# VectorE's comparisons and maxima, cut into pieces and put between the additions to a running block

**Trace summary.** One profiled execution on the slowest core, in us unless ns is written; L12 is line 12 of the kernel. 1 busy time (PEld: TensorE's weight loads), 2 busy tenths in 40 slices (PEclk: granted clock), 3 DMA queues, 4 the chain that ended last, 5 costly groups with the idle time before them and its releaser, 6 DMA issues. The chain is left out here.

```text
span 10413.2 us, 150976 instructions
## 1 busy us (share of the span) xinstructions
PE 6053.8 (58%) x40475; PEld 5007.7 (48%) x40476; DVE 5979.9 (57%) x14207; ACT 2206.3 (21%) x4178; POOL 5111.1 (49%) x5010
## 2 busy tenths in 40 slices
PE   2999487333334444456633336767776487677754
PEld 1677476111112444456433336646665485466644
DVE  6333998777776544420244443367777524677756
ACT  0222000555553000000000000233333003333320
POOL 0677850777701777700077770037776000577750
PEclk6555555555555655578855558856666797566667
DMA  4000243222321222244411111474444106544431
GB/s 141 17 16 15 67 148 108 69 69 71 78 66 48 77 76 76 71 110 118 147 51 51 51 51 21 191 269 123 124 123 105 20 18 273 213 123 124 123 86 20
DMA packets 775787, 976.42 MB, mean 94 GB/s; under 512 B 230819, under 2 KB 589788, under 8 KB 749508
## 3 DMA queue, kind: packets, MB, share of 16 engines
q0 software_dynamic: 186880, 336.04, 12.6%
q1 hardware_dynamic: 290422, 415.17, 11.7%
q10 hardware_dynamic: 298318, 223.32, 7.3%
HBM read 639.97 MB, written 329.94 MB: 93 GB/s over the span
## 5 line engine op out<-in xcount | busy, mean ns | idle before, releaser
L1345 POOL DMA_INDIRECT att_ring<-kv_rows,rec_d x1664 | 1720.2, 1034 | 1966.5 <-issue 1152.1
L1791 PE MATMUL sum_o<-sum_ring,sum_hot 128*128 128x129 f32 (+1 forms) x3328 | 776.8, 427 | 1260.9 <-DVE sum_ring L1734 692.9
L1791 PEld LDWEIGHTS sum_o<-sum_ring,sum_hot 128*128 128x128 f32 x3328 | 723.1, 329 | 1295.4 <-issue 1295.4
L1665 POOL DMA_INDIRECT sum_ring<-rows,rec_d x832 | 797.2, 958 | 985.7 <-ACTq L1653 720.2
L823 POOL DMA_INDIRECT rec_s_dram<-scat_s_stage,scat_s_slots x806 | 931.0, 1155 | 560.2 <-DMA scat_s_slots<-slot_s 323.7
L1665 POOL DMA_INDIRECT sum_ring<-in_x,rec_s x832 | 814.4, 979 | 765.1 <-POOLq L73 499.7
L1487 PE MATMUL att_o<-att_ring,att_hot 128*128 128x144 f32 x3328 | 809.9, 432 | 376.6 <-DVE acc L1388 376.6
L1487 PEld LDWEIGHTS att_o<-att_ring,att_hot 128*128 128x128 f32 x3328 | 753.1, 315 | 412.2 <-issue 228.4
L823 POOL DMA_INDIRECT rec_d_dram<-scat_d_stage,scat_d_slots x806 | 784.9, 974 | 259.1 <-issue 238.7
L1475 PE MATMUL att_q<-att_q_parts,att_hot_t 128*128 x4992 | 671.9, 263 | 232.5 <-issue 158.0
L1388 DVE TENSOR_TENSOR acc<-acc,att_o 128x144 f32 x1664 | 505.4, 304 | 344.5 <-issue 114.3
(11 more groups left out here) (498 smaller groups left out, 12178.3 us busy)
## 6 DMA issues: line engine op xcount, KB each, us to landing
kv_rows<-expkv_out SPq DMA_DIRECT2D x200, 1024.0 KB, 11.2
blocks<-acc ACTq DMA_DIRECT2D x135, 512.0 KB, 3.3
att_row<-row_d SPq DMA_DIRECT2D x208, 256.0 KB
acc<-dst_key ACTq DMA_DIRECT2D x62, 832.0 KB, 6.1
sum_block<-blocks SPq DMA_DIRECT2D x650, 64.0 KB
sum_block<-blocks ACTq DMA_DIRECT2D x600, 64.0 KB
sum_row<-row_s SPq DMA_DIRECT2D x104, 256.0 KB
att_ring<-kv_rows,rec_d POOLq DMA_INDIRECT x1664
```

The costliest lines, as they stand in the source:

```text
L1345: pool.indirect_dma_start(ring[:, g % U, c, 0:2 * D], None, table, bass.IndirectOffsetOnAxis(ap=records[:, at, field:field + 1].bitcast(U3 ...
L1665: pool.indirect_dma_start(ring[:, k, c, 0:D], None, table, bass.IndirectOffsetOnAxis(ap=records[:, at, field:field + 1].bitcast(U32), axis ...
L1791: mm = nc.tensor.matmul(sums(k, c), hot[:, k, c, :], ring[:, k, c, :], start=True, stop=True)
```

**Timings so far.**

| what | value |
|---|---|
| measured time, median of 3 (lowest to highest) | 10406.96 us (10405.72 to 10413.65) |
| profiled execution, its own time | 10415.01 us |
| its span | 10413.2 us |
| granted TensorE clock, mean of the span | 0.618 of full speed |
| additions of `merge` (L906), first and last start | 1831.9 and 3253.3 us |
| maxima (L948), first and last start | 1840.5 and 3341.1 us |
| busy from 2000 to 2400 us | PE 140.53, VectorE 287.60, ScalarE 222.29, GpSimd 304.15 us |
| granted clock from 2000 to 2400 us | 0.50 |

**Reference program.**

```
row_max = segment_max(lrelu, rows, N)                 # first layer: the maxima
ex = exp(lrelu - row_max[rows]); coefs = ex / segment_sum(ex, rows, N)[rows]
x = layernorm(x + relu(segment_sum(coefs[:, None] * x[cols], rows, N)))
msg = (dinv[row] * dinv[col])[:, None] * h[row]       # second layer, twice
out = segment_sum(msg, col, N) + b                    # = dinv * (blocks summed with dinv * h)
x = layernorm(x + relu(...))                          # then a relational and an attention layer
```

**Change tried.** The two comparisons over 8 chunks or windows become 8 comparisons of 128 columns each. The columns of the second set of windows and the maxima of the group before are issued piece by piece between the additions of the first set; the columns of the next first set and the one-hot columns of the next group between the additions of the second set. An addition waits for the last one in front of itself instead of behind it. TensorE signals a set of windows at its first four products too, and VectorE begins on that signal. In the last seven steps, which have no additions, the pieces follow one another.

```diff
--- before.py
+++ after.py
@@ -858,7 +858,7 @@
         gap = ph.sb("gap", [P, WG, P], BF16)
         col_s, col_d = ph.sb("col_s", [P, P]), ph.sb("col_d", [P, P])
         ps_w = ph.ps("w", [P, 2, 512])
-        s_hs, s_hd, s_blk = ([ph.sem(f"{n}{k}") for k in range(2)] for n in ("hs", "hd", "blk"))
+        s_hs, s_hd, s_half, s_blk = ([ph.sem(f"{n}{k}") for k in range(2)] for n in ("hs", "hd", "half", "blk"))
         s_wr = [ph.sem(f"wr{r}") for r in range(4)]
         s_col, s_gap, s_run = ph.sem("col"), ph.sem("gap"), ph.sem("run")
         hot = ph.sb("hot", [P, 2, GC, P], BF16)
@@ -886,26 +886,50 @@
         @block.vector
         def _(dve):
             def one_hot(g, k, n):
-                if later(n):
-                    dve.wait_ge(s_miss[k], n)
-                nc.vector.tensor_tensor(hot[:, k], over(S.iota_row[:], GC), wide(fields[:, bass.ds(g * GC, GC), 1], P),
-                                        ALU.is_equal).then_inc(s_hot[k], 1)
+                def part(c):
+                    if c == 0 and later(n):
+                        dve.wait_ge(s_miss[k], n)
+                    op = nc.vector.tensor_scalar(hot[:, k, c, :], S.iota_row[:], fields[:, bass.ds(g * GC + c, 1), 1], None, ALU.is_equal)
+                    if c == GC - 1:
+                        op.then_inc(s_hot[k], 1)
+                return part
 
             def hot_dst(w, u, m):
-                if later(m):
-                    dve.wait_ge(s_blk[u], m)
-                nc.vector.tensor_tensor(hot_d[:, u], over(col_d[:], WG), wide(S.win_d[:, bass.ds(w * WG, WG)], P),
-                                        ALU.is_equal).then_inc(s_hd[u], 1)
-
-            def merge(w, u, m, r, i):
-                dve.wait_ge(s_blk[u], m + 1)
+                def part(j):
+                    if j == 0 and later(m):
+                        dve.wait_ge(s_blk[u], m)
+                    op = nc.vector.tensor_scalar(hot_d[:, u, j, :], col_d[:], S.win_d[:, bass.ds(w * WG + j, 1)], None, ALU.is_equal)
+                    if j == WG - 1:
+                        op.then_inc(s_hd[u], 1)
+                return part
+
+            def maxima(g, k, tiles):
+                def part(c):
+                    if c or later(g):
+                        dve.wait_ge(s_up, g * GC + c)
+                    mx = S.mx[:, bass.ds(tiles[c], 1), 0]
+                    nc.vector.tensor_tensor(mx, mx, top[:, k, c:c + 1], ALU.max).then_inc(s_up, 1)
+                return part
+
+            def merge(w, u, m, r, i, between):
+                dve.wait_ge(s_half[u], m + 1)
                 if later(i):
                     dve.wait_ge(s_wr[r], i * 16)
                 for j in range(WG):
+                    if j == WG // 2:
+                        dve.wait_ge(s_blk[u], m + 1)
+                    if j or later(w):
+                        dve.wait_ge(s_run, w * WG + j)
                     kept = run[r][:, j - 1, :] if j else run[r - 1][:, WG - 1, :]
                     nc.vector.scalar_tensor_tensor(out=run[r][:, j, :], in0=kept, scalar=S.win_m[:, bass.ds(w * WG + j, 1)],
                                                    in1=ps_w[:, j // 4, (j % 4) * P:(j % 4 + 1) * P], op0=ALU.mult, op1=ALU.add).then_inc(s_run, 1)
-                    dve.wait_ge(s_run, w * WG + j + 1)
+                    for part in between:
+                        part(j)
+
+            def plain(parts):
+                for part in parts:
+                    for j in range(WG):
+                        part(j)
 
             ch = Chain(dve, s_split)
             nc.vector.memset(S.mx[:], -BIG)
@@ -918,7 +942,7 @@
             nc.vector.memset(col_d[:, TILE + 1:P], float(4 * N_PAD))
             nc.vector.memset(col_d[:, SPARE:SPARE + 1], float(4 * N_PAD)).then_inc(s_col, 1)
             dve.wait_ge(s_col, 2)
-            hot_dst(0, 0, 0)
+            plain([hot_dst(0, 0, 0)])
 
             ch.link(nc.vector.tensor_copy(S.score_of[:], fields[:, :, 2:3]))
             ch.link(nc.vector.tensor_copy(part[:, :, 0:1], S.score_of[:]))
@@ -926,29 +950,31 @@
             ch.link(nc.vector.tensor_copy(part[:, :, 1:2], rest[:]))
             ch.link(nc.vector.tensor_tensor(rest[:], rest[:], part[:, :, 1:2], ALU.subtract))
             ch.link(nc.vector.tensor_copy(part[:, :, 2:3], rest[:]))
-            one_hot(0, 0, 0)
+            plain([one_hot(0, 0, 0)])
 
             def step(i, first, last, build):
-                tiles = load_tiles(nc, mybir.EngineType.DVE, tile_of, i * 2, 2 * GC)
+                if first:
+                    tiles = [None] * GC + load_tiles(nc, mybir.EngineType.DVE, tile_of, 0, GC)
+                else:
+                    tiles = load_tiles(nc, mybir.EngineType.DVE, tile_of, i * 2 - 1, 2 * GC)
                 for k in range(2):
                     g = i * 2 + k
-                    if not (last and k):
-                        one_hot(g + 1, 1 - k, i + k)
+                    ahead = [] if last and k else [one_hot(g + 1, 1 - k, i + k)]
+                    behind = [] if first and not k else [maxima(g - 1, 1 - k, tiles[k * GC:(k + 1) * GC])]
                     if build:
-                        for u in range(2):
-                            hot_dst(g * 2 + u + 1, 1 - u, g + u)
-                            merge(g * 2 + u, u, g, k * 2 + u, i)
+                        merge(g * 2, 0, g, k * 2, i, [hot_dst(g * 2 + 1, 1, g)] + behind)
+                        merge(g * 2 + 1, 1, g, k * 2 + 1, i, [hot_dst(g * 2 + 2, 0, g + 1)] + ahead)
+                    else:
+                        plain(ahead + behind)
 
                     dve.wait_ge(s_full[k], i + 1)
                     nc.vector.tensor_reduce(top[:, k], ps_m[:, k, :].rearrange("p (c e) -> p c e", e=P), AX_X,
                                             ALU.max).then_inc(s_read[k], 1)
                     dve.wait_ge(s_read[k], i + 1)
-                    for c in range(GC):
-                        mx = S.mx[:, bass.ds(tiles[k * GC + c], 1), 0]
-                        nc.vector.tensor_tensor(mx, mx, top[:, k, c:c + 1], ALU.max).then_inc(s_up, 1)
-                        dve.wait_ge(s_up, g * GC + c + 1)
 
             steps(dve, step)
+            plain([maxima(2 * IT - 1, 1, load_tiles(nc, mybir.EngineType.DVE, tile_of, 2 * IT - 1, GC))])
+            dve.wait_ge(s_up, NCH)
 
         @block.scalar
         def _(act):
@@ -1013,6 +1039,8 @@
                     for j in range(4):
                         mm = nc.tensor.matmul(ps_w[:, h, j * P:(j + 1) * P], hot_s[:, u, h * 4 + j, :], hot_d[:, u, h * 4 + j, :],
                                               start=True, stop=True)
+                    if h == 0:
+                        mm.then_inc(s_half[u], 1)
                 mm.then_inc(s_blk[u], 1)
 
             def step(i, first, last, build):
```

**Estimate beforehand.** ScalarE's chain after the late one-hot columns, then VectorE's longer runs, set a half step: 6.4 + 4.6 + 0.9 + 5.6 = 17.5 us against 15.8. Taking 1.5 us more for 90 halves gave 10,545 us, 8 in 10 between 10,430 and 10,690.

**Effect.** Run time went up by 1.3%.

The changed kernel takes 10547.99 us (median of 4, 10538.0 to 10553.79) against 10406.34 for the kernel before, measured beside it: ratio 1.0134, 95% interval 1.0116 to 1.0151, slower by 1.3%. The prediction was 10,545.

What follows compares the result with a forecast made beforehand.

Steps and rivals of the forecast that it cites:

- ScalarE's order: After the one-hot columns: mask, copy of score parts, 8 source gaps, Relu, before PE sums the next windows; 5.4 us.
- The sum of the prediction: A half step of the stretch with additions: 6.4 + 4.6 + 0.9 + 5.6 = 17.5 us, against 15.8 before.
- ScalarE's chain, the first products, signals: Before a half's first addition: 5.4 us from mask to Relu, four matmuls of 0.61 us and signals, some 6.4 us.
- first set of additions with destination pieces and maxima: First run of a half step: eight additions with fillers between them, 8 x 0.58 = 4.6 us.
- the second set's wait for products: Between the two runs: destination columns end with the run before, so the second run waits another 0.9 us.
- second set with destination and one-hot pieces: Second run of a half step: eight additions with pieces between them, 8 x 0.70 = 5.6 us.
- an allowance for overlap: Pieces may overlap better than estimated, so 1.5 us more was taken for each of 90 halves, 138 us.
- One reading of the kernel before: VectorE's half step before the change was said to hold two large comparisons, beside additions, the reduction and maxima.
- The strongest way to the other side: Pieces slip wholly into the gaps, additions keep 0.49 us: half step 15.1 us, about 10,345 us; faster given 0.1.

**Why the prediction was right.**

**The main cause: the one-hot columns are done too late for the fixed order of ScalarE and TensorE.** The change puts them between the additions of the second set of windows. They are complete only when that set ends, and only then can ScalarE begin its mask, its copy, the eight gaps and the Relu, on which the products of the next set depend. In the changed kernel VectorE waits 5.3 to 5.5 us for those products ahead of the first set of a half, where the kernel before waited for products once in the whole stretch (4.1 us). With only the places of the one-hot columns and of the maxima exchanged, all pieces kept, that wait was gone and the kernel took 10194.43 us: 2.2% less than the kernel before, where the change as it stands took 1.3% more. So the exchange alone is worth 3.6% of the time, some 365 us, and decides the sign. It moves the maxima too, but from 2000 to 3100 us nothing there waited for a maximum except two other maxima, for 0.3 us in all. And in the kernel before, moving the uncut one-hot columns alone behind the additions cost 1.1%, with nothing cut or interleaved.

The trace names it in the list of what the instructions on the block products waited for (us, times). The kernel before, the changed kernel, and then the one with the places exchanged:

```profile
  PE scat_d_w L1014: 4.1, 1
```

```profile
  PE scat_d_w L1040: 562.6, 179
```

```profile
  PE scat_d_w L1040: 68.4, 88
```

562.6 us over 90 halves are 6.3 us a half; with the places exchanged 0.8 are left, nearly all of it the wait of the second set.

The prediction named ScalarE's order alone. TensorE's order holds the products nearly as long: the transposes and sums for the maxima, which need the copy and the mask, stand ahead of them and take 3.4 us (2402.59 to 2405.97). The products start at 2406.01, 0.04 us after the last of these sums and 0.15 us after the Relu's end (2405.86); in all 58 halves from 2000 to 3000 us it is at most 0.06 us after the sums and 0.14 to 0.15 after the Relu. The sum of the prediction didn't need this second path, since the two end together. But an earlier Relu alone would find TensorE still busy with those sums; this wasn't tried.

**The terms of the sum.** The prediction took a half step of 17.5 us as four terms, and the trace of the changed kernel has 17.47 for one half (17.35 on average):

| term | predicted, us | measured, us |
|---|---|---|
| from the end of the second set to the next first addition: ScalarE's chain, the first products, signals | 6.4 | 6.60 (2417.73 to 2424.33) |
| first set of additions with destination pieces and maxima, then the second set's wait for products | 4.6 + 0.9 | 5.67 (2406.86 to 2412.53) |
| second set with destination and one-hot pieces | 5.6 | 5.20 (2412.53 to 2417.73) |
| more than before, a half, after an allowance for overlap | 1.5 | 1.56 (140.2 / 90) |

The second set was 0.4 us dearer in the sum than on the chip: an addition holds the engine for 0.26 us instead of the estimated 0.28, and a piece for 0.195 instead of 0.21 (starts at 2412.53, 2412.79, 2412.99, 2413.18). The other two terms were 0.2 us too small each, and the errors nearly cancel. The last step was a choice: the sum stood 1.7 us above the 15.8 of before, and 1.5 was taken, since pieces "may overlap better". (90 halves of 1.5 us make 135 us, not the 138 that the prediction wrote.) So the mechanism and the size of its terms were right, while a forecast within 3 us of the measured time is luck. One reading of the kernel before was wrong without bearing on the sum: a half has three large comparisons, not two.

**The strongest way to the other side**, a half step of 15.1 us and a time of 10,345 us, needed the additions to a running block to stay 0.49 us apart with all pieces inside the gaps. In the changed kernel they went to 0.56 to 0.67 us in the first set and 0.65 in the second: a gap of 0.15 us can't hold a piece of 0.195, let alone two. With 0.65 the second set takes 5.2 us where eight additions took 3.9. The time can fall below that of the kernel before, as the exchange shows, but by ending the wait for the products and not by pieces that fit into the gaps.

**The price of the pieces.** A piece seems to pay a fixed cost that the large comparison paid once. With the comparisons of the kernel before cut and left in place, eight pieces took 1.57 us against 1.14, that is 0.43 us over seven more instructions, an estimated 0.061 us each, and the kernel became 1.3% slower. The estimate takes the price of a column as unchanged, though a piece is another operation (`tensor_scalar` for `tensor_tensor`). One row of the kernel before bears on that: a `tensor_scalar` (L1271) with the same types and 896 columns took 1.07 us, a piece of 128 takes 0.28, so a column costs 1.03 ns, and 1,024 would take an estimated 1.20 us, close to the uncut comparison's 1.23.

The Trainium skill, Perfetto Trace Analysis, section Optimizing Scalar/DVE Operations, gives a data-access overhead of about 60 ns for each VectorE instruction on SBUF and about 125 ns on PSUM. These runs agree with the first (61 ns). They fit the difference of the two as well, as an addition that reads PSUM holds the engine 0.065 us longer than a piece of the same 128 columns (0.26 against 0.195); the addition is another operation too, so this isn't shown apart.

The prediction had this cost inside its runs of additions. That it equals the change's net loss is a coincidence of sizes: it is paid as well in the kernel with the places exchanged, which is 2.2% faster than before. There the filled gaps, the maxima that no longer stand alone and the shorter waits outweigh it; how much each of them gives wasn't tried.

**The half signal**, by which VectorE begins a set after four of its eight products, helps, as a set's first addition waits for TensorE: without it the changed kernel was slower by another 79 us. It is a gain inside a wait that the change itself made.

**Not separated:** what the late destination columns cost by themselves (0.93 us before the second set in the changed kernel, 0.59 to 0.80 with the places exchanged) wasn't tried.

**What to carry to other kernels.**

When work is slipped into an engine's gaps, ask of every piece who consumes its last part, and what that consumer does, in program order, before it gives something back. A piece that starts a long chain on another engine belongs early, one that nobody waits for can stand late. In this change the two kinds of filler stood in each other's place. Busy share misleads on this: VectorE's fell from 72% to 64% (2000 to 2400 us) while the time rose, and was 83% in the fastest kernel, the one with the places exchanged. It fell since the work that was taken out from between two waits had been covering a chain that still takes 6.5 us.

**What the runs showed of the hardware that was not expected.**

Once in two halves VectorE loads the numbers of the tiles whose maxima it updates. In the kernel before, it sits idle there for 1.84 us with nothing that the profile shows to wait for ("issue"); that the loading is the cause was inferred from its place in the program. In the changed kernel this idle time vanished inside the wait for the products. It came back as 2.70 us in the kernel with the places exchanged, where nothing covers it, and is the largest of VectorE's waits that are left in the stretch. The waits of that kernel, VectorE from 2000 to 3100 us (us in total, times, longest):

```profile
DVE acc L924 <- issue: 104.2, 41, 2.9
DVE h L924 <- PE scat_d_w L1040: 31.2, 39, 0.8
DVE acc L924 <- PE scat_d_w L1040: 22.8, 36, 0.8
```

Why it is longer there was not tried.
